# A layer of linear attention beside three quantised feed-forward blocks: how the reciprocal deviations of the blocks reach all partitions

### Which function is being tuned?

```python
def _L0_ffn_ref(x, qweights, scales, biases, lora_a, lora_b, ln_gamma, ln_beta):
    ...
    h = x
    for blk in range(3):
        i0, i1 = (2 * blk, 2 * blk + 1)
        y = _qlora_linear(h, qweights[i0], scales[i0], biases[i0], lora_a[i0], lora_b[i0])
        y = _layernorm(y, ln_gamma[blk], ln_beta[blk])
        y = jax.nn.gelu(y, approximate=False)
        y = _qlora_linear(y, qweights[i1], scales[i1], biases[i1], lora_a[i1], lora_b[i1])
        h = y + h
    return h
...
x = L0_attn_x
xn = _layernorm(x, axis=-1)
x = x + _L0_attn_ref(xn, ...) + _L0_ffn_ref(xn, ...)
```

### What was edited?

Four reciprocals per partition are written by a transfer to a line of 512 in device memory (`rs_line`, one for each half); when that has landed, a second transfer reads the line onto all 128 partitions of `rb`. SyncE issues both, and waits between them. The transposes leave TensorE, the copies leave ScalarE, and the "rs" uses leave the lists of PSUM banks, with two neighbours exchanged in the order of engines (a turn of squares with a transpose of the input; the low part of weights 4 with an elu of q) and `k` 1 and 3 moved from the side bank to the ring. The line is in the order partition, then tile, so `ffn_normalise` reads `rb` with a stride of four elements.

```diff
+        rs_line = nc.dram_tensor("rs_line", (2, BANK), F32, kind="Internal").ap()
...
-ON_SIDE = {("k", 1), ("k", 3), ("rs", 1, 0), ("g",), ("m",), ("out", 1), ("out", 3),
+ON_SIDE = {("g",), ("m",), ("out", 1), ("out", 3),
...
+            def spread_rstd(i, h, j):
+
+                sp.wait_ge(frstd_ready[h], nth(i, NBLK, j))
+                sp.dma_start(rs_line[h:h + 1].rearrange("o (p t) -> (o p) t", p=P), rsf[:, h, :]
+                             ).then_inc(line_ready[h], 16)
+                sp.wait_ge(line_ready[h], 16 * nth(i, NBLK, j))
+                sp.dma_start(rb[:, h, :], rs_line[h:h + 1].broadcast_to([P, BANK])).then_inc(rb_ready[h], 16)
...
                 load_row(gamma_r, gamma.unsqueeze(0))
+                spread_rstd(0, 0, 0)
+                spread_rstd(0, 1, 0)
                 load_res(0, 0, HEAD)
                 load_res(0, 1, HEAD)
                 next_x(0, 0)
                 next_x(0, 1)
+                spread_rstd(0, 0, 1)
+                spread_rstd(0, 1, 1)
+                spread_rstd(0, 0, 2)
+                spread_rstd(0, 1, 2)
                 store(0, 0)
                 store(0, 1)
...
                 load_res(i, 1, BODY)
                 next_x(i, 0)
                 next_x(i, 1)
+                spread_rstd(i, 0, 0)
+                spread_rstd(i, 1, 0)
+                spread_rstd(i, 0, 1)
+                spread_rstd(i, 1, 1)
+                spread_rstd(i, 0, 2)
+                spread_rstd(i, 1, 2)
                 store(i, 0)
                 store(i, 1)
...
-            def rb_copy(i, h, j, at):
-                r, n = rotating(i, ("rs", h, j), at)
-                act.wait_ge(rot_full[r], n + 1)
-                act.activation(rb[:, h, :], RB[r][:], ACT.Copy).then_inc(rb_ready[h], 1)
...
-                dve.wait_ge(rb_ready[h], nth(i, NBLK, j))
-                dve.scalar_tensor_tensor(fw[:, h, m, :], FB[h][m][:], b1c[:, m, j:j + 1], rb[:, h, :],
+                dve.wait_ge(rb_ready[h], 16 * nth(i, NBLK, j))
+                dve.scalar_tensor_tensor(fw[:, h, m, :].rearrange("p (t n) -> p t n", t=HT),
+                                         FB[h][m][:].rearrange("p (t n) -> p t n", t=HT), b1c[:, m, j:j + 1],
+                                         rb[:, h, :].rearrange("p (n t) -> p t n", t=HT),
                                          ALU.add, ALU.mult).then_inc(yn_ready[h], 1)
...
-            def spread_rstd(i, h, j, at):
-
-                r = take(i, ("rs", h, j), at)
-                pe.wait_ge(frstd_ready[h], nth(i, NBLK, j))
-                for t in range(HT):
-                    ins = pe.transpose(RB[r][:, t * P:(t + 1) * P], rsf[:, h, t:t + 1].broadcast_to([P, P]), ident[:])
                 ins.then_inc(rot_full[r], 1)
```

More of the change, by code:

```diff
@@ L39 @@
     ("w", 3), ("sumv",), ("var", 0, 0), ("k", 0), ("var", 1, 0), ("k", 1),
[1 row of a table removed]
[1 row of a table added]
     ("q", 0, 1), ("w", 5), ("q", 1, 0), ("q", 1, 1), ("g",), ("var", 0, 1),
[3 rows of a table removed]
+    ("var", 1, 1), ("shift",), ("vk",), ("m",), ("out", 0), ("out", 1), ("var", 0, 2),
+    ("xt", 0, 0), ("xt", 0, 1), ("out", 2), ("var", 1, 2), ("out", 3), ("xt", 1, 1), ("xt", 1, 0)
 ]
 BODY_USES = [
[6 rows of a table removed]
+    ("k", 1), ("k", 0), ("var", 0, 0), ("k", 2), ("k", 3),
+    ("var", 1, 0), ("q", 0, 1), ("q", 0, 0), ("q", 1, 0), ("g",),
+    ("var", 0, 1), ("var", 1, 1), ("q", 1, 1), ("vk",), ("m",), ("out", 0), ("xt", 0, 0), ("var", 0, 2), ("out", 1),
+    ("out", 2), ("xt", 0, 1), ("var", 1, 2), ("out", 3), ("xt", 1, 1), ("xt", 1, 0)
 ]
 TAIL_USES = [
[3 rows of a table removed]
-    ("m",), ("out", 0), ("var", 0, 2), ("out", 1), ("rs", 0, 2), ("out", 2),
-    ("var", 1, 2), ("out", 3), ("rs", 1, 2)
[3 rows of a table added]
+    ("m",), ("out", 0), ("var", 0, 2), ("out", 1), ("out", 2),
+    ("var", 1, 2), ("out", 3)
 ]
 USES = (HEAD_USES, BODY_USES, TAIL_USES)
-ON_SIDE = {("k", 1), ("k", 3), ("rs", 1, 0), ("g",), ("m",), ("out", 1), ("out", 3),
+ON_SIDE = {("g",), ("m",), ("out", 1), ("out", 3),
            ("w", 1), ("w", 3), ("w", 5), ("sumv",), ("xt0", 0, 1)}
@@ L232, in block_kernel @@
         ffn_full = [[sem(f"ffn_full{h}{m}") for m in range(NC)] for h in range(2)]
-        sq_ready, sqs_ready, fsum_ready, fvar_ready, frstd_ready, rb_ready, yn_ready, g_ready, h_ready = (
+        sq_ready, sqs_ready, fsum_ready, fvar_ready, frstd_ready, line_ready, rb_ready, yn_ready, g_ready, h_ready = (
             [sem(f"{n}{h}") for h in range(2)]
-            for n in ("sq_ready", "sqs_ready", "fsum_ready", "fvar_ready", "frstd_ready", "rb_ready", "yn_ready", "g_ready",
-                      "h_ready"))
+            for n in ("sq_ready", "sqs_ready", "fsum_ready", "fvar_ready", "frstd_ready", "line_ready", "rb_ready",
+                      "yn_ready", "g_ready", "h_ready"))
         e_ready, k_ready, ks_ready, ss_ready, sse_ready, guess_ready, guess_sq_ready, \
@@ L735, in head @@
                 k_exp(0, 1, HEAD)
-                rb_copy(0, 0, 0, HEAD)
                 k_square(0, 1)
                 k_exp(0, 2, HEAD)
-                rb_copy(0, 1, 0, HEAD)
                 gelu(0, 0, 0, 0)
@@ L749, in head @@
                 k_square(0, 2)
+                weights_high(4)
                 q_exp(0, 0, 1, HEAD)
-                weights_high(4)
                 k_square(0, 3)
@@ L760, in head @@
                 square(0, 1, 1, 1, HEAD)
-                rb_copy(0, 0, 1, HEAD)
                 gelu(0, 0, 1, 0)
                 g_copy(0)
-                rb_copy(0, 1, 1, HEAD)
                 gelu(0, 0, 1, 1)
@@ L777, in head @@
                 xt_copy(1, 0, 1, HEAD)
-                rb_copy(0, 0, 2, HEAD)
                 square(0, 1, 2, 0, HEAD)
@@ L783, in head @@
                 g_higher(0, 0, 2, 1)
-                rb_copy(0, 1, 2, HEAD)
                 ln1_normalise(1, 1, HEAD)
@@ L798, in body @@
                 square(i, 1, 0, 0, BODY)
-                rb_copy(i, 0, 0, BODY)
                 square(i, 1, 0, 1, BODY)
@@ L805, in body @@
                 gelu(i, 0, 0, 1)
-                rb_copy(i, 1, 0, BODY)
                 g_higher(i, 0, 0, 1)
@@ L821, in body @@
                 q_exp(i, 1, 0, BODY)
-                rb_copy(i, 0, 1, BODY)
                 gelu(i, 0, 1, 0)
@@ L826, in body @@
                 g_higher(i, 0, 1, 1)
-                rb_copy(i, 1, 1, BODY)
                 gelu(i, 1, 1, 0)
@@ L839, in body @@
                 square(i, 1, 2, 0, BODY)
-                rb_copy(i, 0, 2, BODY)
                 square(i, 1, 2, 1, BODY)
@@ L845, in body @@
                 g_higher(i, 0, 2, 1)
-                rb_copy(i, 1, 2, BODY)
                 gelu(i, 1, 2, 0)
@@ L863, in tail @@
                 k_exp(i, 2, TAIL)
-                rb_copy(i, 0, 0, TAIL)
                 k_square(i, 2)
@@ L869, in tail @@
                 gelu(i, 0, 0, 1)
-                rb_copy(i, 1, 0, TAIL)
                 g_higher(i, 0, 0, 1)
@@ L883, in tail @@
                 q_exp(i, 1, 0, TAIL)
-                rb_copy(i, 0, 1, TAIL)
                 gelu(i, 0, 1, 0)
@@ L887, in tail @@
                 gelu(i, 0, 1, 1)
-                rb_copy(i, 1, 1, TAIL)
                 g_higher(i, 0, 1, 1)
@@ L900, in tail @@
                 square(i, 1, 2, 1, TAIL)
-                rb_copy(i, 0, 2, TAIL)
                 gelu(i, 0, 2, 0)
-                rb_copy(i, 1, 2, TAIL)
                 gelu(i, 0, 2, 1)
@@ L1237, in head @@
                 h_higher(0, 0, 0, 1)
+                weights_low(4)
                 q_elu(0, 0, 1, HEAD)
@@ L1240, in head @@
                 k_sum(0, 3)
-                weights_low(4)
                 k_rstd(0)
@@ L1478, in read_by @@
                     "var": lambda h, j: (fvar_ready[h], nth(i, NBLK, j)),
-                    "rs": lambda h, j: (rb_ready[h], nth(i, NBLK, j)),
                     "k": lambda p: (k_ready, nth(i, NT // 2, p)),
@@ L1617, in turn_squares @@
                     ins = pe.transpose(RB[r][:, t * P:(t + 1) * P], sqs[:, h, t * P:(t + 1) * P], ident[:])
-                ins.then_inc(rot_full[r], 1)
-            def spread_rstd(i, h, j, at):
-                r = take(i, ("rs", h, j), at)
-                pe.wait_ge(frstd_ready[h], nth(i, NBLK, j))
-                for t in range(HT):
-                    ins = pe.transpose(RB[r][:, t * P:(t + 1) * P], rsf[:, h, t:t + 1].broadcast_to([P, P]), ident[:])
                 ins.then_inc(rot_full[r], 1)
@@ L1827, in head @@
                 project_k(0, 1, HEAD)
-                spread_rstd(0, 0, 0, HEAD)
                 project_k(0, 2, HEAD)
-                spread_rstd(0, 1, 0, HEAD)
                 weight_transpose(4)
@@ L1851, in head @@
                 add_g(0, 4, HEAD)
-                spread_rstd(0, 0, 1, HEAD)
                 turn_squares(0, 1, 1, HEAD)
@@ L1856, in head @@
                 add_g(0, 7, HEAD)
-                spread_rstd(0, 1, 1, HEAD)
                 shift_sums()
@@ L1872, in head @@
                 first_high(0, 1, 2, HEAD)
```

(16 more changed lines are left out.)

### Where does the old version spend its time?

How to read it: one execution, slowest core, us unless ns; L and a number is a source line. 1 busy time by engine, 2 the same in 40 slices (tenths; PEclk the granted TensorE clock), 3 DMA queues, 4 the chain that set the end, 5 groups by cost and what they waited for, 6 DMA issues and landing times.

```text
span 606.9 us, 10623 instructions
## 1 busy us (share of the span) xinstructions
PE 579.0 (95%) x3429; PEld 498.7 (82%) x3429; DVE 529.8 (87%) x1204; ACT 405.0 (67%) x619; POOL 418.1 (69%) x393
## 2 busy tenths in 40 slices
PE   7999999999999999999999999999999999999995
PEld 6787889788897879878897888978799787987885
DVE  4689898898988989898997998989898898989797
ACT  3774666848767567766768487684876757786742
POOL 5776666777765876658668687568767596776774
PEclk9999999999999999999999999999999999999999
DMA  9103001400032000500004000240004100030001
GB/s 263 45 2 133 7 2 56 153 2 1 1 124 83 0 0 28 162 17 0 0 35 173 0 0 0 79 128 0 0 0 158 49 0 0 35 105 0 2 0 71
DMA packets 11461, 29.02 MB, mean 48 GB/s; under 512 B 2592, under 2 KB 4272, under 8 KB 11440
## 3 DMA queue, kind: packets, MB, share of 16 engines
q1 hardware_dynamic: 11408, 28.74, 14.0%
q10 hardware_dynamic: 32, 0.02, 0.0%
HBM read 20.37 MB, written 8.39 MB: 47 GB/s over the span
## 4 chain that ended last, share of the span: by engine, by line
PE 67%; DVE 11%; issue 7%; ACT 7%; POOL 6%; DMA 1%; ACTq 0%; POOLq 0%; DVEq 0%
PE bank L1525 18%; PE bank L1652 9%; PE bank L1531 9%; PE bank L1641 7%; PE bank L1663 5%; PE bank L1598 5%; PE bank L1617 3%; PE bank L1625 2%; PE bank L1608 2%; ACT fw L651 2%; DVE fw L944 2%; POOL gl L264 2%; ACT L651 2%; POOL hTl L269 2%; POOL sqs L426 1%
## 5 line engine op out<-in xcount | busy, mean ns | idle before, releaser
L264 POOL TENSOR_TENSOR gl<-fw,gh 128x512 fp32r<-128x512 f32 x80 | 102.9, 1301 | 41.5 <-DVE gh L958 33.5
L641 ACT ACTIVATE fw<-bank,b1c 128x512 f32<-128x512 f32 x96 | 62.1, 685 | 71.8 <-PE bank L1531 71.8
L426 POOL TENSOR_TENSOR sqs<-fw 128x512 f32<-128x512 f32 x48 | 62.4, 1299 | 64.7 <-ACT fw L641 64.2
L269 POOL TENSOR_TENSOR hTl<-hT,hTh 128x512 fp32r<-128x512 f32 x40 | 59.6, 1506 | 38.1 <-DVE hTh L962 36.8
L944 DVE SCALAR_TENSOR_TENSOR fw<-bank,b1c,rb 128x512 f32<-128x512 f32 x96 | 68.4, 747 | 15.7 <-ACT rb L647 15.4
L651 ACT ACTIVATE fw<-fw,vec 128x512 f32<-128x512 f32 x96 | 74.5, 808 | 10.9 <-DVE fw L944 10.4
L1652 PE MATMUL bank<-K,XN 128*128 128x256 f32 x256 | 61.5, 379 | 0.0
L401 POOL TENSOR_TENSOR rsf<-vef,neghalf 128x4 f32<-128x4 f32 x48 | 50.3, 1049 | 14.1 <-DVE vef L935 12.6
L1652 PEld LDWEIGHTS bank<-K,XN 128*128 128x128 f32 x256 | 46.8, 190 | 6.4 <-issue 0.2
L401 POOL TENSOR_TENSOR rs<-ve,neghalf 128x2 f32<-128x2 f32 (+1 forms) x48 | 40.0, 835 | 13.7 <-DVE ve L1052 6.4
L452 POOL TENSOR_TENSOR qTl<-eq,qTh 128x512 fp32r<-128x512 f32 x32 | 43.8, 1368 | 4.4 <-DVE qTh L1015 4.4
(11 more groups left out here) (170 smaller groups left out, 1703.7 us busy)
## 6 DMA issues: line engine op xcount, KB each, us to landing
X<-in_L_attn_x_dram SPq DMA_DIRECT2D x16, 512.0 KB, 6.3
RES<-in_L_attn_x_dram SPq DMA_DIRECT2D x16, 512.0 KB, 4.4
out_dram<-RES SPq DMA_DIRECT2D x14, 512.0 KB, 2.8
XNB<-in_L_ffn_qweights_dram SPq DMA_DIRECT2D x2, 512.0 KB, 7.0
out_dram<-RES SPq DMA_DIRECT2D x4, 256.0 KB, 2.0
RES<-in_L_ffn_qweights_dram SPq DMA_DIRECT2D x1, 512.0 KB, 8.7
Y<-in_L_ffn_lora_a_dram SPq DMA_DIRECT2D x4, 96.0 KB, 4.8
Wp<-in_L_attn_Wq_dram SPq DMA_DIRECT2D x1, 256.0 KB, 5.0
```

The source lines that it names most:

```text
L264: engine.tensor_tensor(gl[:, h, m, :], fw[:, h, m, :], gh[:, h, m, :].bitcast(F32), ALU.subtract).then_inc(g_low[h][m], 1)
L269: engine.tensor_tensor(hTl[m][:, half(h)], hT[m][:, half(h)], hTh[m][:, half(h)].bitcast(F32), ALU.subtract).then_inc(h_low[h][m], 1)
L426: pool.tensor_tensor(sqs[:, h, :], fw[:, h, 0, :], fw[:, h, 1, :], ALU.add).then_inc(sqs_ready[h], 1)
L641: act.activation(fw[:, h, m, :], FB[h][m][:], ACT.Square, bias=b1c[:, m, j:j + 1]).then_inc(sq_ready[h], 1)
```

### How fast was the old version?

| | before |
|---|---|
| time, median of 2 runs | 608.88 us |
| span of the profiled execution | 606.9 us |
| TensorE busy (PE) | 579.0 us, 95% |
| VectorE busy (DVE) | 529.8 us, 87% |
| GpSimd busy (POOL) | 418.1 us, 69% |
| ScalarE busy (ACT) | 405.0 us, 67% |
| chain that ended last | PE 67%, DVE 11%, issue 7%, ACT 7%, POOL 6%, DMA 1% |
| transposes of `rsf` (L1625) | 192, 29.1 us busy, TensorE idle 8.9 us before them |
| copies to `rb` (L647) | 48, 28.5 us busy, 595 ns each |

### Faster or slower?

Change in run time: +41.8%.

The kernel took 865.44 us in the median against 608.88 us before, a ratio of 1.418 (95% interval 1.411 to 1.425): 256.6 us slower, 32 us for each of the eight batches. The range forecast ended at 695 us.

What follows compares the result with a forecast made beforehand. The prediction took TensorE to bound the kernel; six inner batches' losses, net of savings and covered work, gave 54 us, with the first and last batches some 55 us in sum: 664 us, 80% between 628 and 695 us.

Steps and rivals of the forecast that it cites:

- TensorE as the bound: Whole kernel: TensorE works 579.0 us of 606.9 and carries 67% of the chain of waits, so it sets the time.
- 7 us lost in the first of the three blocks: First spread of a batch queues behind residual and input loads; the product started at 330.03 starts near 337.
- 2.5 in the second: Block 1 of each inner batch: the longer round trip loses about 2.5 us.
- 4 in the third: Block 2 of an inner batch: about 1 us for the first half, 3 us for the second, nothing left to fill TensorE.
- less 2 us covered: Each inner batch: some of the 11 us loss is covered by work that piles up, say 2 us.
- estimated at 4.6 us: Each round trip through device memory: write, read and 0.3 us for issue, 3.2 us more than before each time.
- 2.0 for the write and 2.3 for the read: Round trip's two legs: small write estimated from a 256 KB store's 2.0 us; read onto 128 partitions 2.3 us.
- 7 of 13.5 us: Inner batch: first spread's queueing costs 7 us of the 13.5 us lost over three blocks, before the 2.6 us saving.
- 329.5: First spread of a batch: last X load issued by 324.6, taking 6.3 us, so the write can hardly move before 329.5.
- 55: Whole kernel: six inner batches give 54 us, first and last about 4 us each less their saving, some 55 us.
- 21 us were credited for TensorE's transposes: TensorE: each of 48 spreads holds it 0.44 us, so dropping them frees at most 21 us.

### Why was the prediction wrong?

The direction was right and the size far off: 664 us was forecast, 628 to 695, and the kernel takes 865.44 us. The main cause is the round trip through device memory, waited for at each of 48 normalisations: VectorE is idle 209.2 us ahead of them where it was idle 15.7 us before. With the transfers still running but the factors taken from a tile on chip, the kernel took 647.15 us, so the wait is worth 218 of the 256.6 us.

- **What bounds the kernel.** The prediction took TensorE as the bound (95% busy, 67% of the chain before) and asked only where TensorE's next product would start later. But VectorE, 87% busy, empties TensorE's banks and makes its operands in a fixed order. Once VectorE stands still, TensorE's other work stops as well: a projection that needs nothing of the round trip waited 9.04 us for a PSUM bank which VectorE was to empty after the normalisation, and seven such waits come to 56.7 us, where there were none before. This is the step that failed.
- **What of the wait is hidden.** The prediction let other work hide most of it: 7 us lost in the first of the three blocks, 2.5 in the second, 4 in the third, less 2 us covered, for an inner batch. Measured, VectorE's idle time at the normalisation is 209.2 / 8 = 26 us a batch on average. VectorE has work of its own for about 2.4 us, and for less than 4 us in every inner batch, between the variance and the normalisation, and before the change that was about as long as the reciprocals, transposes and copy took, so little was left to cover more. With the write to device memory left out, which shortened each round trip by 2.1 us, 101.4 us of idle time went, 48 times the whole 2.1 us, and the kernel took 753.33 us. With more of VectorE's independent work moved ahead of the normalisation, 46.8 us of this idle time went, and the kernel took 849.88 us, only 15.6 us less.
- **How long it is.** It was estimated at 4.6 us, with 2.0 for the write and 2.3 for the read. The write takes 1.4 us and the read 3.8, and 5.3 us pass from issue to the normalisation where nothing stands in the way. The read of one line onto 128 partitions was the term too small. The Trainium skill, page "DMA: Bandwidth & Descriptors", section "Anatomy of one DMA — SWDGE (gpsimd) path", gives a fixed cost of about 2.0 us plus bytes over 436 GB/s for GpSimd's path, which as an estimate would be 2.0 and 2.6 us. For SyncE's transfers here the traces show 1.4 and 3.8 us, and they decide.
- **The queue.** That the first write of an inner batch stands behind the loads was right: it took 6.0 to 7.5 us to land where the median of all was 1.4, and VectorE waited 8.3 to 10.4 us there. It was taken for the largest part, 7 of 13.5 us in such a batch. With the transfers of the first block ahead of the loads the kernel took 844.44 us, only 21 us less. Two slips in the working change little: by the rows it names, the last load lands at 330.9 us and not at 329.5, and its terms add up to 57 us and not to 55.
- **The stride.** The prediction left out that the normalisation now reads its factors four floats apart. One took 1120 ns instead of 747 ns, and with the round trip kept and unit stride alone the kernel took 834.7 us, 31 us less. The Trainium skill, page "SBUF — State Buffer", section "Specifications (TRN2)", says that SBUF has lines of 16 bytes and that each step to a new line costs; four floats are 16 bytes, so every element lies in a new line. The traces agree, with 746 ns in unit stride and 1120 ns with four floats; no other stride was tried.
- **What the removed work is worth.** 21 us were credited for TensorE's transposes. With the wait and the stride both gone the kernel took 625.7 us, still 1.024 times the time before (1.020 to 1.029), so even without any wait this change brings nothing of the 21 us. TensorE was busy for only 6.8 us less than before and idle for 25.1 us more; it waited 11.3 us for VectorE's `gh`, the high part of the second product's operand (2.1 before), and 9.0 us for banks. Whether the new use of banks, the new order or the transfers that still ran are to blame stays open.

Taken away one after the other, the parts are 218 us for the wait, 21.5 us for the stride once the wait is gone, and 17 us for the rest of the change net of what it frees. That they add up to the whole follows from taking them in a row; in another order the shares shift, as the 31 us for the stride with the wait in place show.

### What carries over to other kernels?

A transfer through device memory in place of a short hop between engines has to be priced by its round trip, times the number of times, against the work that already stands in the waiting engine's order between cause and use; here that was full already, and of 48 x 5.3 = 254 us, or somewhat more with the queueing, 218 reached the end. Ask not only which engine is busiest, but which engines stop when the waiting one stops: a 95% busy engine is no bound once another empties its banks in a fixed order. And count what a layout chosen for the transfer does to the operation that reads it.

### What did the runs show of the hardware that was not expected?

- A read of 2 KB in device memory onto 128 partitions took 3.8 us in the median when the line had just been written (3.0 to 4.2), and 3.1 us when it came from the input instead, in the kernel without the write. What makes the difference was not taken apart.
- A stride of four floats on one of the two 128x512 operands cost VectorE 374 ns on 746 ns.
- Behind the residual and input loads (four transfers of 512 KB) on the same queue, a write of 2 KB took 6.0 to 7.5 us to land; ahead of them it took 1.4 us in five of six batches. A read of 256 KB that ran beside such loads took 4.0 to 6.2 us, where it took 3.6 to 4.0.
- TensorE's granted clock followed its pauses: 0.998 before, 0.874 after the change with 75% busy, 0.984 with the waits taken away and 89% busy. After 9.04 us of idleness the granted clock was 0.50 and a pair of products took 1.22 us; some 6 us later it was 1.00 and the pair took 0.62 us, the ratio of 1.2 to 2.4 GHz. What the lower clock cost by itself was not measured apart.
